# Relational attention over edges ordered by target and relation, in one pass for all relations; row look-ups in other phases

## The chip, the cores and the metric

One core of one Trainium2 chip runs the whole program in one launch. The metric is the device time of that launch in microseconds (us). All arrays are in the chip's memory when it starts. The engines named here are PE (TensorE), DVE (VectorE), ACT (ScalarE), POOL (GpSimd) and SP (SyncE, which only starts transfers); they have queues of their own and wait for each other through semaphores.

## The reference

A graph network of four layers over N = 50000 nodes with 128 channels and E = 25000 edges. Each layer's output is added to its input and normalized per node. Layer 0 is an attention for each of R = 4 relations with H = 8 heads, then an attention over the relations' results and the node itself:

```python
def rel_gat(W, a_s, a_d, b, mask):                  # one relation; vmapped over four
    x = (node_inp @ W).reshape(N, H, D)
    es = jnp.einsum('nhd,hd->nh', x, a_s)
    ed = jnp.einsum('nhd,hd->nh', x, a_d)
    logit = jax.nn.leaky_relu(es[src] + ed[dst], NEG_SLOPE)
    logit = jnp.where(mask[:, None], logit, -1e+30)
    mx = jnp.maximum(jax.ops.segment_max(logit, dst, num_segments=N), -1e+30)
    p = jnp.exp(logit - mx[dst]) * mask[:, None]
    den = jax.ops.segment_sum(p, dst, num_segments=N)
    alpha = p / jnp.where(den > 0, den, 1.0)[dst]
    out = jax.ops.segment_sum(alpha[..., None] * x[src], dst, num_segments=N)
    ...
h = gelu(rel_out) @ W_cross                         # per relation
S = node_inp @ W_self
ent = concatenate([S[None], h])                     # R + 1 candidates per node and head
alpha = softmax(leaky_relu(ls + ld), over the candidates that are present)
out = sum(alpha * ent) + bias_lang
```

Layer 1 weighs each edge's source row by a product of source and target, layer 2 has three rounds of two edge perceptrons (by a second edge type) with means per target, layer 3 two hypergraph convolutions. A node without edges takes part in the dense operations only.

## The kernel before

The edges are padded to EP = 25088, that is NC = 49 chunks of CH = 512 edges, each U = 4 tiles of P = 128. `graph_layers` (L2721) runs phases one after another; between two phases all engines meet.

`sort_edges` (L164) orders the edges by target and, a second time, by source: a counting loop of 49 steps, in which DVE makes one-hot rows of the keys' digits (L267, L268) and PE adds them, then a loop of 49 steps that computes each edge's place and in which POOL scatters the edge's record to it, 128 records at once (L436). `derive_orders` (L446) reads the ordered records and stores flags for each edge: whether it goes on a run of the same target (`run_d`), where a maximum must start again (`reset_d`), the relation (`rel_d`) and so on. `dense_pass` (L661) does the part of all layers that needs no edges, for 49 groups of nodes; POOL has three operations per group there (L818, L824, L830), DVE ten.

`relational_attention` (L2177) is layer 0. For each chunk POOL gathers source rows and target rows, and 12 more gathers per chunk look up small records of node numbers (`found_*`) for later phases. PE turns the rows to channels x edges. The logits of all relations and heads are 32 rows x 512 edges; DVE masks them by relation and gets the running maximum, the factors and the running sum by scans along the edges. Then the loop of `relation(r, ...)` runs for r = 0 to 3: PE spreads weight, factor and inverse of relation r from 8 rows to 128 channels (three matmuls in three bf16 parts each, L2334, L2335, L2338) and multiplies the source rows by `W_rel[r]` (L2333), DVE makes weight x row (L2578), the scan (L2581) and the product with the inverse (L2590); ACT applies Gelu (L2459), PE multiplies by `W_cross` (L2344) and gives the logits of the second attention (L2345). Every edge carries a result for each of the four relations this way; only the last edge of a target's run is right, and later phases take that row. The softmax over five candidates, the mixing (L2634, L2641) and the norm follow, one chunk later.

The order on each engine is written out by hand: `body` for one chunk, with the parts of neighbouring chunks between the four relations. The first three chunks and the last two are unrolled, the rest is a loop of two chunks. At the end the found row numbers are turned around for the reversed order, column by column (196 copies, L2714).

`count_runs` (L538) then counts each node's edges by scans along all edges and stores inverses. `edge_attention` (L1370) and `edge_perceptrons` (L1490) run three phases more over the chunks: POOL gathers four tiles of source rows per chunk (L152), DVE turns the rows of a target into a running value (L1222) and sums messages by scans (L1473). The helper `gather` (L151) issues one indirect transfer on POOL for 128 rows.

Of the kernel before, what the change touches and what calls it, by code (L numbers as in the profile page):

```python
# [31 lines left out]
P = 128  # L32
# [131 lines left out]
def sort_edges(nc, records, const, by_dst, by_src, node_rows):  # L164
# [4 lines left out]
    with Phase(nc, "sort") as ph:  # L169
# [3 lines left out]
        rec = ph.sb("rec", [P, NT, 4], I32)  # L173
        keyi, digit = two("keyi", [P, NT], I32), two("digit", [P, NT], I32)
        key, hi, lo = two("key", [P, NT]), two("hi", [P, NT]), two("lo", [P, NT])
        keys_of = two("keys_of", [P, CH], I32)
# [24 lines left out]
        s = {x: ph.sem(x) for x in ("loaded", "ones", "sentinel", "sent_out", "passed", "digits", "rows", "rows_T", "node", "node_out")}  # L201
# [6 lines left out]
        def _(sp):  # L208
# [17 lines left out]

            def position(g, first):
                for k in both:
                    if not first:
                        sp.wait_ge(s[f"rank{k}"], g)  # L230
                    sp.dma_start(keys_of[k][:], rows(const["dst_src"][k], g)).then_inc(s[f"keys_of{k}"], 16)
# [9 lines left out]
        def _(dve):  # L241
# [9 lines left out]
            for k in both:  # L251
                dve.tensor_copy(keyi[k][:], rec[:, :, k]).then_inc(s["digits"], 1)
                dve.wait_ge(s["digits"], 5 * k + 1)
                dve.tensor_copy(key[k][:], keyi[k][:])
                dve.tensor_scalar(digit[k][:], keyi[k][:], 7, None, ALU.arith_shift_right).then_inc(s["digits"], 1)
                dve.wait_ge(s["digits"], 5 * k + 2)
                dve.tensor_copy(hi[k][:], digit[k][:]).then_inc(s["digits"], 1)
                dve.wait_ge(s["digits"], 5 * k + 3)
                dve.tensor_scalar(digit[k][:], keyi[k][:], 127, None, ALU.bitwise_and).then_inc(s["digits"], 1)
                dve.wait_ge(s["digits"], 5 * k + 4)  # L260
                dve.tensor_copy(lo[k][:], digit[k][:]).then_inc(s["digits"], 1)
                dve.wait_ge(s["digits"], 5 * k + 5)
# [49 lines left out]
            for q in range(3):  # L312
# [3 lines left out]
                dve.tensor_copy(node[0:HI - 3 * P, 3, :, q], turned[0:HI - 3 * P, 3 * P:4 * P]).then_inc(s["node"], 1)  # L316

            def position(g, first):
# [4 lines left out]
                for k in both:  # L324
# [27 lines left out]
                    dve.tensor_copy(recst[k][:], rec[:, bass.ds(g * U, U), :])  # L352
# [5 lines left out]
        def _(pe):  # L358
            pe.wait_ge(s["loaded"], 16 * 8)

# [25 lines left out]
            pe.wait_ge(s["node"], 4)  # L386

# [43 lines left out]
        def _(pool):  # L431
            def position(g, first):
# [10 lines left out]

def derive_orders(nc, w, tables, flat):  # L446

    HB = RC // P
# [1727 lines left out]
def relational_attention(nc, w, tab, flat, att, kept, node_rows, rows_at):  # L2177

    RH = R * H
# [639 lines left out]
```

## Time and profile before

| | |
|---|---|
| median of 3 runs (7888.12 to 7900.89) | 7890.2 us |
| the profiled execution's own time | 7901.17 us |
| span of its trace | 7899.4 us |
| relational attention, start to end | 1657 to 3909 us |
| busy share of the span | PE 66%, DVE 69%, POOL 50%, ACT 26% |

### The profile page before, as it was taken

Reading aid. Unit: us, or ns where it says so; the run is one execution under the profiler, and the core shown is the slowest. Engines: PE = TensorE matmul, PEld = TensorE weight load, DVE = VectorE, ACT = ScalarE, POOL = GpSimd, SP = SyncE. Lnnn points to the kernel's source line nnn. Section 1 sums busy time; section 2 is a strip of 40 time slices with the busy share of each in tenths; the row PEclk is TensorE's granted clock in tenths of the full one; section 3 lists DMA queues with packets and bytes.
Section 4 is the critical chain, followed back from the end, with each engine's and each line's share of the span. In section 5 each row is a group of like instructions: output and inputs, shape, how many; then the busy total and the mean of one; then the engine's idle time right before and its main releaser. Section 6 shows DMA issues by size and latency. Waiting matters only on the chain. (4 is left out here: it accounts for less than half of the span.)

```text
span 7899.4 us, 87971 instructions
## 1 busy us (share of the span) xinstructions
PE 5216.6 (66%) x21252; PEld 3487.6 (44%) x21252; DVE 5417.5 (69%) x13262; ACT 2082.5 (26%) x3444; POOL 3979.5 (50%) x3679
## 2 busy tenths in 40 slices
PE   4666489958888888888535588787788653351111
PEld 1333255536666666666423344444555443251100
DVE  9888668858888888888778744444788734533333
ACT  0111156634444444444200122222111110120000
POOL 0555334445444444444134444343555576677777
PEclk9888799966666767676566799899889865555555
DMA  1111168821111111110134444444444368873333
GB/s 8 36 37 37 56 249 296 295 87 20 22 21 21 22 21 22 20 23 19 16 108 143 130 139 143 128 140 130 138 141 145 120 203 209 204 206 98 82 82 72
DMA packets 516557, 807.59 MB, mean 102 GB/s; under 512 B 201132, under 2 KB 211404, under 8 KB 516303
## 3 DMA queue, kind: packets, MB, share of 16 engines
q1 hardware_dynamic: 375309, 592.17, 24.0%
q0 software_dynamic: 112896, 162.60, 9.9%
q10 hardware_dynamic: 28224, 51.39, 1.7%
q8 instruction: 46, 0.75, 0.0%
q14 instruction: 82, 0.67, 0.0%
HBM read 525.15 MB, written 287.21 MB: 103 GB/s over the span
## 5 line engine op out<-in xcount | busy, mean ns | idle before, releaser
L2344 PE MATMUL l_ps_h<-l_wcross,l_g 128*128 128x128 f32 x1568 | 569.8, 452 | 63.5 <-ACT l_g L2459 63.5
L2344 PEld LDWEIGHTS l_ps_h<-l_wcross,l_g 128*128 128x128 f32 x1568 | 443.8, 328 | 135.4 <-ACT l_g L2459 76.5
L1804 PE MATMUL l3d_ps_src<-l3d_ident,l3d_src_tile 128*128 128x128 f32 x196 | 53.3, 427 | 648.4 <-DMA l3d_src_tile<-edge_tab,rows_at_sum_s 629.9
L1706 DVE SCALAR_TENSOR_TENSOR l_msg<-l_ps_m,l_eb,l_kind 64x512 f32<-64x512 f32 x147 | 109.0, 742 | 535.5 <-PE l_ps_m L1599 525.2
L2333 PE MATMUL l_ps_y<-l_src_T,l_wrel 128*128 128x512 f32 x392 | 351.3, 994 | 140.0 <-ACT l_parts_p L2416 140.0
L2345 PEld LDWEIGHTS l_ps_a<-att,l_g 128*128 128x128 f32 x1568 | 441.2, 329 | 0.0
L152 POOL DMA_INDIRECT l_found_src_d<-node_rows,l_look_index_src_d x196 | 185.5, 947 | 506.1 <-DMA l_look_index_dst_s<-f_dst_s 460.6
L152 POOL DMA_INDIRECT l_src_tile<-t_x,rows_at_last_r x196 | 218.3, 1114 | 438.9 <-POOLq L70 221.4
L436 POOL DMA_INDIRECT by_dst<-sort_recst,sort_pos x196 | 193.7, 988 | 482.6 <-DVE sort_pos L354 445.8
L2345 PE MATMUL l_ps_a<-att,l_g 128*128 128x8 f32 x1568 | 400.7, 328 | 0.0
L406 PE MATMUL sort_ps_look<-sort_place,sort_loT 128*128 128x391 f32 x784 | 354.1, 584 | 60.2 <-DVE sort_looked L344 60.1
L152 POOL DMA_INDIRECT l_src_tile<-t_h,rows_at_last_r x196 | 221.0, 1127 | 301.8 <-PE l_ps_src L1294 219.6
L152 POOL DMA_INDIRECT l_src_tile<-t_x,rows_at_first_d x196 | 221.4, 1129 | 297.3 <-PE l_ps_src L1294 217.0
L152 POOL DMA_INDIRECT l_dst_tile<-in_x,l_dst_index x196 | 288.9, 1474 | 162.0 <-DMA l_dst_index<-f_dst_d 116.3
L157 POOL DMA_INDIRECT out<-l_put_tile,l_put_index x196 | 214.2, 1093 | 273.3 <-DMA l_put_index<-f_put_d 206.1
L2443 ACT COPY l_ent<-l_ps_h 128x512 f32<-128x512 f32 x294 | 172.0, 585 | 678.9 <-PE l_ps_a L2345 581.8
L1610 PEld LDWEIGHTS l_ps_out<-l_n,l_hid 65*128 65x128 f32 x1176 | 312.1, 326 | 79.9 <-issue 60.9
L152 POOL DMA_INDIRECT l_src_tile<-in_x,l_src_index x196 | 186.3, 950 | 308.5 <-DMA l_src_index<-f_src_d 263.1
L1294 PE MATMUL l_ps_src<-l_ident,l_src_tile 128*128 128x128 f32 x784 | 154.8, 331 | 269.2 <-DMA l_src_tile<-t_x,rows_at_last_r 141.6
L1804 PEld LDWEIGHTS l3d_ps_src<-l3d_ident,l3d_src_tile 128*128 128x128 f32 x196 | 35.0, 217 | 666.5 <-issue 646.0
L2127 DVE TENSOR_TENSOR l3d_u<-l3d_ps_out,l3d_resb 128x512 f32<-128x512 f32 x49 | 33.9, 692 | 422.1 <-PE l3d_ps_out L2103 422.1
L1294 PEld LDWEIGHTS l_ps_src<-l_ident,l_src_tile 128*128 128x128 f32 x784 | 108.0, 167 | 455.0 <-issue 298.7
(423 smaller groups left out, 16501.1 us busy)
## 6 DMA issues: line engine op xcount, KB each, us to landing
t_x<-dense_x SPq DMA_DIRECT2D x147, 512.0 KB, 3.5
t_h<-dense_h SPq DMA_DIRECT2D x98, 512.0 KB, 4.0
sort_keys_of<-in_dst_src SPq DMA_DIRECT2D x98, 256.0 KB, 3.0
dense_x<-in_x SPq DMA_DIRECT2D x49, 512.0 KB, 5.4
out<-dense_x SPq DMA_DIRECT2D x49, 512.0 KB, 2.7
l_dst_tile<-t_x SPq DMA_DIRECT2D x98, 256.0 KB
l_dst_run<-f_run_r SPq DMA_DIRECT2D x98, 256.0 KB, 3.3
l_dst_run<-f_run_d SPq DMA_DIRECT2D x98, 256.0 KB, 3.4
```

The lines of the kernel that those rows point to most:

```text
L152: pool.indirect_dma_start(out=tile[:, u, :], out_offset=None, in_=table, in_offset=bass.IndirectOffsetOnAxis(ap=index[:, u:u + 1], axis=0) ...
L157: pool.indirect_dma_start(out=table, out_offset=bass.IndirectOffsetOnAxis(ap=index[:, u:u + 1], axis=0), in_=tile[:, u, :], in_offset=None ...
L406: pe.matmul(ps_look[k][j % 2][:, 0:HI], loT[k][:, j * P:(j + 1) * P], place[k][:], start=True, stop=True).then_inc(s[f"look{k}"], 1)
L436: pool.indirect_dma_start(out=ordered, out_offset=bass.IndirectOffsetOnAxis(ap=pos[k][:, j:j + 1], axis=0), in_=recst[k][:, j, :], in_offs ...
L1294: ins = pe.transpose(slot(self.ps, u), self.tile[b][:, u, :], ident[:])
L1610: ins = pe.matmul(ps_out[:, u * C:(u + 1) * C], slot(hid, u), n2[:], start=True, stop=not last)
L1706: dve.scalar_tensor_tensor(out=msg[:], in0=ps_m[0:64, :], scalar=eb2[:, 0:1], in1=kind[:], op0=ALU.add, op1=ALU.mult).then_inc(s["msg"], 1)
L1804: ins = pe.transpose(slot(ps, u), tile[:, u, :], ident[:])
L2333: pe.matmul(ps_y[:], wrel[:, r, :], T["src"][par][:], start=True, stop=True).then_inc(s[f"y_ps{r}"], 1)
L2344: pe.matmul(ps_h[:, u * C:(u + 1) * C], slot(g[r % 2], u), wcross[:], start=True, stop=True)
L2345: ins = pe.matmul(ps_lg[:, u, r + 1, :], slot(g[r % 2], u), att[:, 8 * H:9 * H], start=True, stop=True)
L2443: act.copy(ent[par][:, :, k, :], ps_h[:].rearrange("p (u c) -> p u c", u=U)).then_inc(done, 1)
```

## The change

1. In `sort_edges` the records are first put in the order of their relation (counts by DVE, 196 scatters by POOL from `rec` to `by_rel`), loaded again, and their digits are computed again; the later sort by target keeps that order inside a target. The keys that are compared are stored to `keys_flat` and read from there.
2. `derive_orders` also stores flags for runs of the same target and relation (`reset2_d`), one-hot rows of the relation, a row `skip_d` that excludes an edge which doesn't end such a run, and, by the new class `RunTotals`, the counts and inverses that `count_runs` gave. `count_runs` goes; the weights of nodes get a small phase `weigh_nodes` after the first edge perceptron.
3. The 12 look-up gathers per chunk leave `relational_attention`. The class `LookUp` does four per step in `dense_pass`, four per chunk in `edge_attention` and four per chunk in the first `edge_perceptrons`; its `fetch` issues `gather` on POOL. The found row numbers are reversed by two pairs of matmuls instead of 196 copies.
4. `relational_attention` is written anew. Since the edges of a target are ordered by relation, each edge computes only its own relation: four masked copies of the source rows (`xm`, one on DVE, three on POOL) go through four matmuls into one PSUM bank. The 8 heads x 16 blocks of an edge are held on 128 partitions x 128 columns, so groups of four small matmuls bring them there (`to_blocks`) and back (`from_blocks`). A second set of scans runs the softmax over the relations of a target. The program is unrolled: 53 rounds, each with five stages on chunks i, i-1, i-2, i-3 and i-4.

The core of the diff, from the new `relational_attention` (the old body is removed):

```diff
+            def to_blocks(out, terms, done):
+                for k, (weights, values) in enumerate(terms):
+                    for b in range(4):
+                        ins = pe.matmul(out[part(b), :], weights, cols(values, b), start=k == 0, stop=k == len(terms) - 1,
+                                        skip_group_check=True)
+                ins.then_inc(s[done], 1)
+            def from_blocks(out, weights, terms, done):
+                for k, values in enumerate(terms):
+                    for b in range(4):
+                        ins = pe.matmul(out[:, b, :], weights[part(b), :], values[part(b), :], start=k == 0,
+                                        stop=k == len(terms) - 1, skip_group_check=True)
+                ins.then_inc(s[done], 1)
```

PE in a round (waits left out but for the shared ones):

```diff
+                if live(c3):
+                    to_blocks(b_own, [(heads_b[:], skip[c3 % 2]), (lang_dst[:], dstT[c3 % 4]), (lang_cross[:], g[c3 % 2])], "ls")
+                    from_blocks(w_lp, spread_own, [own, own2], "lp")
+                if live(c2):
+                    pe.matmul(ps_y[:], brel3[:], is_rel[c2 % 2][:], start=True, stop=False, skip_group_check=True)
+                    for r in range(R):
+                        ins = pe.matmul(ps_y[:], wrel[:, r, :], xm[r][:], start=False, stop=r == R - 1, skip_group_check=True)
+                    to_blocks(b_den, [(pick[:], den[c2 % 2])], "den_ps")
+                if live(c4):
+                    pe.matmul(ps_h[:], wself[:], dstT[c4 % 4][:], start=True, stop=True).then_inc(s["S"], 1)
+                if live(c2):
+                    from_blocks(w_inv, spread_inv, [rd], "rdB")
+                if live(c1):
+                    turn(dst_tile, s_dst, c1, "dstT_ps")
+                    to_blocks(b_logit, [(att[:, 0:RH], srcT[c1 % 2]), (att[:, RH:2 * RH], dstT[c1 % 4])], "logit")
+                if live(c4):
+                    to_blocks(b_den2, [(pick[:], den2[c4 % 2]), (pick[:], w0)], "den2_ps")
+                if live(c1):
+                    from_blocks(w_l, spread_rel, [sel, sel2], "L_ps")
+                if live(c1 + 1):
+                    turn_src(c1 + 1)
+                if live(c4):
+                    from_blocks(w_inv2, spread_inv, [rd2], "rd2B")
+                if live(c3):
+                    pe.matmul(ps_h[:], wcross[:], g[c3 % 2][:], start=True, stop=True).then_inc(s["h"], 1)
+                if live(c4):
+                    for u in range(U):
+                        ins = pe.transpose(ps_y[:, u * C:(u + 1) * C], slot(out2, u), ident[:])
+                    ins.then_inc(s["o"], 1)
```

DVE in a round, in its order: `den2` scan, `u0`, `wh`, `num2` scan, `den` scan, four statistics, `mx2` scan, their four ends, `e2`, a carry, `xm0`, `py` = p x ps_y, `rd` (reciprocal, 128 x 128), `num` scan, `rstd`, `t0`, `shift`, `ro`, `tot`, `sel` (128 x 128), `rd2` (reciprocal), `mx` scan, `e`, `out2`, a carry. ACT: Exp for `wt`, `k2`, `p`, `w0`, the copy `srcT`, `own` and `own2`, Exp for `cc`, the copy `lpc`, Sqrt, the copy `dstT`, four normalizations, `sel2`, Gelu, the copy `lk`. POOL:

```diff
+            for i in range(ROUNDS):
+                if live(i + 2):
+                    fetch_src(i + 2)
+                if live(c3):
+                    pool.wait_ge(s["m2"], c3 + 1)
+                    pool.tensor_tensor(d3[:], mx2[c3 % 2][:, 0:CH], reset[c3 % 2][:], ALU.add).then_inc(s["d3"], 1)
+                    pool.tensor_tensor(d4[:], d3[:], mx2[c3 % 2][:, 1:CH + 1], ALU.subtract).then_inc(s["d4"], 1)
+                if live(i):
+                    for r in (1, 2, 3):
+                        ins = pool.tensor_tensor(xm[r][:], only[r][b][:], srcT[b][:], ALU.mult)
+                if live(i + 2):
+                    fetch_dst(i + 2)
+                if live(i):
+                    pool.wait_ge(s["m"], i + 1)
+                    pool.tensor_tensor(d1[:], mx[b][:, 0:CH], reset2[b][:], ALU.add).then_inc(s["d1"], 1)
+                    pool.tensor_tensor(d2[:], d1[:], mx[b][:, 1:CH + 1], ALU.subtract).then_inc(s["d2"], 1)
```

In the other phases:

```diff
+            gate(pool, s["rel_at"], 1, s["passed"])
+            for t in range(NT):
+                pool.indirect_dma_start(out=by_rel, out_offset=bass.IndirectOffsetOnAxis(ap=rel_at[:, t:t + 1], axis=0),
+                                        in_=rec[:, t, :], in_offset=None).then_inc(s["by_rel"], 16)
...
                     pool.tensor_tensor(x2[b][:], x1[b % 2][:], each_node(r1[b % 2]), ALU.mult).then_inc(s["x2"], 1)
+                    seen.fetch(pool, 4 * k, 2)
...
                     pool.tensor_tensor(u4[b][:], x3[b][:], each_row(b2c), ALU.add).then_inc(s["u4"], 1)
+                    seen.fetch(pool, 4 * k + 2, 2)
...
             stream.fetch(pool, i, s_passed)
+            if look_up and i:
+                look_up.fetch(pool, (i - 1) * U, U)
```

## Rows read from the trace of the kernel before

**Rows 1.** The page, busy time and share of the span of each engine.

```profile
PE 5216.6 (66%) x21252; PEld 3487.6 (44%) x21252; DVE 5417.5 (69%) x13262; ACT 2082.5 (26%) x3444; POOL 3979.5 (50%) x3679
```

**Rows 2.** Windows: PE, PEld, DVE, ACT, POOL busy us (count), clock, DMA.

```profile
933.00:960.00 27.00, 5.41 (x24) 5.10 (x24) 6.24 (x16) 2.08 (x6) 0.00 (x0) 0.50 0.51 151
960.00:1645.00 685.00, 566.71 (x4716) 374.19 (x4716) 516.91 (x721) 378.17 (x591) 301.26 (x147) 0.94 0.72 264
1657.00:3909.00 2252.00, 1881.34 (x6470) 1368.18 (x6470) 1926.05 (x4226) 1020.47 (x1620) 1053.07 (x980) 0.68 0.11 21
3908.50:4012.00 103.50, 0.00 (x0) 0.00 (x0) 66.50 (x26) 0.00 (x0) 0.00 (x0) 0.50 0.11 30
...
4481.00:5080.00 599.00, 483.11 (x1661) 268.91 (x1662) 267.38 (x396) 140.03 (x221) 259.66 (x232) 0.91 0.47 136
```

**Rows 3.** Source of L2578: ns min/median/max, first and last start.

```profile
L2578 DVE TENSOR_TENSOR l_py<-l_ps_p,l_y x196: 667/692/693, 1715.4 to 3866.3; 128x512 f32<-128x512 f32 x196
```

**Rows 4.** Groups by line, relational attention, DVE: busy us, mean ns, idle before.

```profile
L2581 DVE TENSOR_TENSOR_SCAN l_num<-l_ps_c,l_ncarry,l_py 128x512 f32<-128x512 f32 x196 | 251.4, 1283 | 6.9
...
L2567 DVE RECIPROCAL l_rdT<-l_dmax 128x128 f32<-128x128 f32 x49 | 46.7, 953 | 1.7
L633 DVE BATCH_NORM_STATS2 l_norm_stats<-l_u 128x6 f32<-128x128 f32 x196 | 42.8, 281 | 1.7
```

**Rows 5.** The same view and stretch, ACT.

```profile
L2459 ACT ACT_TABLE_LOAD x49 | 62.9, 1283 | 0.9
...
L2459 ACT ACTIVATE l_g<-l_ro,l_brel 128x512 f32<-128x512 f32 x196 | 141.7, 723 | 1.3 <-DVE l_ro L2590 0.7
```

**Rows 6.** The same view and stretch, PE.

```profile
L2344 PE MATMUL l_ps_h<-l_wcross,l_g 128*128 128x128 f32 x1568 | 569.8, 452 | 63.5 <-ACT l_g L2459 63.5
L2345 PE MATMUL l_ps_a<-att,l_g 128*128 128x8 f32 x1568 | 400.7, 328 | 0.0
L2333 PE MATMUL l_ps_y<-l_src_T,l_wrel 128*128 128x512 f32 x392 | 351.3, 994 | 140.0 <-ACT l_parts_p L2416 140.0
```

**Rows 7.** Timeline of the dense pass, PE: start us, us, line, records.

```profile
1299.77 1.73 PE L906 MATMUL dense_ps_u<-dense_wplus,dense_xT 128*128 128x128 f32 x14
1301.42 1.08 PE L863 MATMUL dense_ps_h<-dense_hid,dense_fold 64*64 64x512 f32 x4
```

**Rows 8.** Groups by line, dense pass, POOL and DVE.

```profile
L824 POOL TENSOR_TENSOR dense_u<-dense_x,dense_b2c 128x1024 f32<-128x1024 f32 x49 | 115.5, 2357 | 77.1 <-DVE dense_x L1060 77.1
...
L1060 DVE TENSOR_TENSOR dense_x<-dense_u,dense_r 128x1024 f32<-128x1024 f32 x49 | 77.4, 1579 | 3.1 <-DVE dense_r L1056 1.7
...
L1035 DVE TENSOR_TENSOR dense_x<-dense_ps_u,dense_r 128x1024 f32<-128x1024 f32 x49 | 59.9, 1223 | 0.4
```

**Rows 9.** Timeline of relational attention, POOL and DVE, from 2163 us.

```profile
2163.80 3.89 POOL L152 DMA_INDIRECT l_dst_tile<-in_x,l_dst_index  x1 [0.30 <-issue]
...
2163.85 3.03 DVE L2634 TENSOR_TENSOR l_mixed<-l_ent,l_alpha 128x640 f32<-128x640 f32 x4
```

**Rows 10.** Timeline of edge attention, POOL and DVE, from 4202 us.

```profile
4202.02 0.95 POOL L152 DMA_INDIRECT l_src_tile<-t_x,rows_at_last_r  x1 [3.85 <-PE l_ps_src L1294]
4202.38 1.28 DVE L1473 TENSOR_TENSOR_SCAN l_agg<-l_run,l_carry,l_msg 128x512 f32<-128x512 f32 x1
...
4205.40 1.28 DVE L1222 TENSOR_TENSOR_SCAN l_dst_T<-l_dst_run,l_dst_carry,l_dst_fresh 128x512 f32<-128x512 f32 x1
4205.97 1.47 POOL L152 DMA_INDIRECT l_src_tile<-t_x,rows_at_last_r  x1 [0.30 <-issue]
...
4206.80 0.69 DVE L1463 TENSOR_TENSOR l_prod<-l_src_T,l_dst_T 128x512 f32<-128x512 f32 x1
...
4211.28 0.94 POOL L152 DMA_INDIRECT l_src_tile<-t_x,rows_at_last_r  x1 [3.84 <-PE l_ps_src L1294]
```

**Rows 11.** Source of L436 and of L267: ns min/median/max, first and last start.

```profile
L436 POOL DMA_INDIRECT by_dst<-sort_recst,sort_pos x196: 952/958/1240, 206.9 to 920.5; - x196
...
L267 DVE TENSOR_SCALAR sort_lob<-sort_digits,sort_lo x784: 215/248/454, 23.3 to 907.9; 128x128 f16<-128x128 f16 x196
```

More of the change, by code:

```diff
@@ L250, in _ @@
             dve.wait_ge(s["ones"], 2)
[L251 to L262, printed above, removed]
+            dve.tensor_copy(rel[:], rec[:, :, 2]).then_inc(s["rel_step"], 1)
@@ L451, in derive_orders @@
     with Phase(nc, "orders") as ph:
[L452 removed]
+        s = {x: ph.sem(x) for x in ("loaded", "flip", "step", "ready", "stored", "half", "halves", "over", "reversed", "ones",
+                                    "capped", "inverse")}
         f, goes_on = {}, {}
@@ L831, in _ @@
             pool.wait_ge(s["ready"], 3)
-            rounds(pool, body)
+            seen.indices_in(pool)
+            for i in range(PAIRS + LAST):
+                body(i, i % B4)
         @block.tensor
@@ new lines, in relational_attention @@
+        relblk, reset2 = two("relblk", (P, P)), two("reset2")
+        only = [two(f"only{r}_") for r in range(R)]
+        is_rel = two("is_rel", (96, CH), BF16)
+        run, reset, skip = two("run"), two("reset"), two("skip", (1, CH), BF16)
+        srcT, dstT = two("srcT"), two("dstT", count=4)
+        sel, sel2, own, own2, rd, rd2 = (ph.sb(n, [P, P]) for n in ("sel", "sel2", "own", "own2", "rd", "rd2"))
+        lk, lpc, e, p, cc, py, ro, d1, d2 = (ph.sb(n, [P, CH]) for n in ("lk", "lpc", "e", "p", "cc", "py", "ro", "d1", "d2"))
@@ new lines, in relational_attention @@
+        e2, wt, k2, w0, wh, t0, tot, out2, d3, d4 = (ph.sb(n, [P, CH]) for n in (
+            "e2", "wt", "k2", "w0", "wh", "t0", "tot", "out2", "d3", "d4"))
+        xm = [ph.sb(f"xm{r}", [P, CH]) for r in range(R)]
+        mx, mx2 = two("mx", (P, CH + 1)), two("mx2", (P, CH + 1))
+        den, num, den2, num2, g = (two(n) for n in ("den", "num", "den2", "num2", "g"))
+        u0 = two("u0", (P, U, C))
+        stats, mv = ph.sb("stats", [P, U, 6]), ph.sb("mv", [P, U, 2])
+        root, rstd, shift = (ph.sb(n, [P, U]) for n in ("root", "rstd", "shift"))
@@ L2282, in _ @@
+            early(0)
+            sp.wait_ge(s["ready"], 1)
+            for i in range(ROUNDS):
+                if live(i):
+                    mid(i)
+                if live(i - 1):
+                    late(i - 1)
+                if live(i + 1):
+                    early(i + 1)
+                if live(i - 4):
+                    put.keep(sp, i - 4)
+            put.all_kept(sp)
         @block.gpsimd
         def _(pool):
-            def look_ups(c, first):
-                if not first:
-                    gate(pool, s["taken"], c, s["passed"])
-                gate(pool, s["look_index"], 48 * (c + 1), s["passed"])
-                for n in look_index:
-                    for u in range(U):
-                        gather(pool, found[n], node_rows, look_index[n], u, s["looked"])
```

1210 lines of the change are left out of this document (667 added, 543 removed), and 3 rows, old and new, of the table s.

## The prediction

> **What bounds the kernel now.** I read the page first, for the shares of the engines: no engine is busy throughout, DVE leads with 69% and PE follows with 66% [rows 1]. Such a mean hides stages with different limits, so the second view is the one by windows, cut at the phases [rows 2]. The phase of relational attention takes 2252.00 us of the 7899.4, more than any other; in it DVE is busy for 1926.05 us and PE for 1881.34, with the granted clock at 0.68, a mixture of its two levels (1.2 and 2.4 GHz). The third view is a single line by its source. L2578 runs four times a chunk, 196 times from 1715.4 to 3866.3 us [rows 3], so a chunk takes 4 x (3866.3 - 1715.4) / 195 = 44.1 us, of which DVE works 1926 / 49 = 39.3. So this phase is bound by DVE: the loop over four relations repeats a scan of 1283 ns [rows 4] and two products of 692 ns [rows 3] for each. This phase is the one that the change rewrites. In the other phases that it touches I read how much time POOL has left, since the change gives POOL more to do there.
>
> **Relational attention.** All relations of a chunk now go through one sequence. A round (one chunk in each of five pipeline stages) gives DVE six scans over 128 x 512, 6 x 1.28 = 7.7 us; ten products, sums or differences of that size, 10 x 0.69 = 6.9 [rows 3]; two reciprocals of 128 x 128, 2 x 0.95 = 1.9; four statistics, 4 x 0.28 = 1.1 [rows 4]; and nine small ones, by 0.16 each as an estimate from the statistics' row, 1.4. That is 19.0 us where 39.3 were.
>
> The rest of the round is waiting. (a) `ro` frees ACT's Gelu, and the copy `lk` for the next `mx` scan stands behind it on ACT: sel2 0.3, table load 1.28, Gelu 0.72 [rows 5], a copy of that size, put at 0.6, and hops end some 4.1 us after `ro`'s end, while DVE has only `tot`, `sel` and `rd2` (2.0) in between: 2.1 idle. (b) `out2` goes to PE, comes back as `u0`, and PE's `ls`, ACT's `own` and `cc` must be through before the `den` scan: about 4.5 against 3.9 of DVE's own work: 0.6. (c) `py` waits for `ps_y`: four f32 matmuls of 512 columns. In this phase one takes 351.3 / 196 = 1.79 us (two records each) [rows 6], so four take 7.2 at the level seen here; some 1.3 of it shows. (d) DVE's four operations with both inputs in SBUF can meet POOL's work: 1.0, see below. Together 19.0 + 2.1 + 0.6 + 1.3 + 1.0 = 24.0 us a round.
>
> PE's own sum must fit under that. Of its 52 small f32 matmuls (128 columns, 32-row or 32-column tiles) four are independent each time. The dense phase shows that independent tiles run side by side: seven matmuls of 128 columns take 1.73 us (14 records), 0.25 each, so two of 512 columns would take 2.0 one after the other; two such in quarter tiles take 1.08 [rows 7]. With that, 52 / 4 = 13 groups by 0.62 (the price of one in this phase, two lines' (569.8 + 400.7) over 2 x 784, two records each [rows 6]) are 8.1, to which come six wide ones, 10.7, and twelve transposes, about 5: 24 us at the lower level, half at the higher. PE therefore stands close behind, and no gain below 24 is taken from it.
>
> POOL has eight gathers a round, 0.94 + 0.30 = 1.25 us each, 10.0, and seven products of 128 x 512. No such product is in the trace; half of the 128 x 1024 ones gives 2357 / 2 = 1.18 us [rows 8] as the upper bound and DVE's 0.69 as the lower; I take 1.1, so 7.7. With 17.7 of 24 POOL is covered, if it isn't locked out. What does that is in the next rows: a gather that met four products with both inputs in SBUF took 3.89 us instead of 0.94, just until they were over [rows 9]. In the attention that follows, a gather took 1.47 and ended with L1463, again such a product; but beside the scans L1473 and L1222 (also from SBUF) gathers were not stretched [rows 10]. DVE loses too: L1060 takes 1579 ns, L1035, one input in PSUM, 1223 [rows 8]. So `e2`, `xm0`, `tot` and `e` (2.8 us) shut POOL out, giving 20.5 of 24, and four delays of about 0.3 (1579 - 1223 = 0.36) fall on DVE; that is term (d). The Trainium skill, "SBUF — State Buffer", section "Who interferes with whom", would count the scans as well: there a DVE instruction with two SBUF inputs contends with any GpSimd instruction that reads SBUF, and the loser blocks for the whole instruction. By that rule the round would be that of the second rival; the rows agree for the products and don't show it for the scans.
>
> The phase now starts 58 us ahead of its first product [rows 3] and ends 43 after the last. Of these 101 I keep 93 for start, filling and draining (an estimate: the tail's 196 tiny copies go, partly filled rounds come). 49 x 24 + 93 = 1269 us for 2252: -983.
>
> **Sorting.** The counting sort by relation adds some 10 us of small DVE work ahead, and then 196 scatters on POOL. A scatter of L436 takes 0.96 [rows 11], and the 0.30 between two gathers [rows 9] comes to it: 196 x 1.26 = 247 us. They run beside the counting loop, which starts at 23.3 and is over when the first scatter of the positions starts at 206.9. They can't begin before about 33 and so end at 280; then come the reload of the records, the second set of digits, four transposes and the store and reload of the keys, about 17. The positions start at 297 instead of 206: +91. Were half of the scatters stretched by DVE's copies, it would be +150; +60 is the lower end, if the turn is short.
>
> **Orders.** The phase takes 25 of the 27.00 us of its window, DVE only 6.24 [rows 2]: it is loads, a turn and stores. 15 more stores, seven scans and five reciprocals of 98 x 256 come to it: +28, between +10 and +45. The phase of run counts, 103.5 us [rows 2], goes: -103. The small phase for node weights that takes its place has two loads, a turn and a store, much like the orders: +22 (15 to 30).
>
> **Look-ups.** In the dense pass POOL is busy for 301.26 of 685.00 us [rows 2]; 196 gathers add 245, so they fit, but four stand in order ahead of `u4` and `x4` in each of 49 steps, and L824 already meets L1060: +25 with the tail of turns (0 to +80). In edge attention one chunk takes 4211.28 - 4202.02 = 9.26 us, and POOL is idle for 3.84 of it [rows 10]. Four more gathers take 5.0 and a last 0.3, so POOL sets the pace: 5.4 + 5.0 + 0.6 = 11.0, (11.0 - 9.26) x 49 = +85, between +40 and +110. In the first perceptron POOL has 259.66 of 599.00 us [rows 2]; 245 fit, what remains is the tail: +15 (0 to +50).
>
> **Sum.** -983 - 103 + 22 + 91 + 28 + 25 + 85 + 15 = -820. Against the profiled execution (7901.17) that is 7081; the median shown is 11 lower, so 7070.
>
> **Rivals.** *Short rounds.* If PE has the higher level in most of the round, (b) and (c) vanish and the round is about 20 us: 196 less, 6875. For it: the dense pass runs at 0.94; against it: this phase has 0.68 now [rows 2]. *POOL locked out.* If scans shut out POOL's products, 7.7 us are added to its 20.5: 28.2, with late `d2` and `d4` 29. 49 x 5 = +245: 7315. For it: seven of POOL's 15 operations a round are of a new kind that reads two tiles; against it: the gathers beside scans. *Slower: PE one after another.* If the four small tiles don't run side by side, 52 x 0.62 = 32.2, with 10.7, 5 and 1.4 of the rest 49.3 us a round; 49 x 25.3 = +1240: 8310. It decides from the round at which the phase loses what the other terms cost: (2252 - 163 - 93) / 49 = 40.7 us. For it: every group has its own semaphore step and shape, and the tiles are smaller than those seen; against it: the pair in [rows 7]. That the one pass is none can be left out: the rounds hold no loop over relations except in the four matmuls of `ps_y`.
>
> **Chances.** My forecast (rounds of 22 to 26.5) 0.55, short rounds 0.16, POOL locked out 0.20, one after another 0.04, and 0.05 for another round or a phase that grows by more than its bound. A difference of 0.2% (16 us) is about what a measurement of this kernel can tell from none; none of these cases comes near it, and slower are the fourth and a part of the fifth. The range takes the first three: from 6875 less the lower ends of sorting and look-ups to 7315 plus their upper ends, cut where a tenth lies outside on either side: 6820 to 7430.
>
> **What would show it.** Right: rounds of 24 us in the starts of the `num` scan, with DVE at about 0.8 of the phase; waits of the `mx` scan for `lk`; POOL's products at 1.1 us; the four small matmuls of a group starting together; the first scatter of the positions at about 300 us; 11.0 us a chunk in edge attention. Wrong: POOL's products at 2 us or more beside scans, or DVE waiting for `cc`, `k2` or `xm` (then POOL is the bound); PE busy without pause and groups of four at 2.5 us; an edge attention still at 9.3, or a dense pass that grows by more than 80.

## The result, and the profile after

The changed kernel takes 7077.18 us (median of 4 runs, 7048.9 to 7082.39), the kernel before 7889.16 us on the same chip (4 runs): ratio 0.8961, 95% interval 0.8936 to 0.8987. The forecast was 7070. The sum is close; several of its terms are not, and the round of relational attention is bound in another way than the forecast had it.

The page of the changed kernel, busy time and share of each engine, against [rows 1]: DVE and PE lose, POOL gains.

```profile
span 7047.1 us, 84844 instructions
## 1 busy us (share of the span) xinstructions
PE 4199.1 (60%) x21321; PEld 2577.5 (37%) x21321; DVE 4485.1 (64%) x10675; ACT 1662.7 (24%) x2854; POOL 4687.2 (67%) x4218
```

The windows of the changed kernel, cut at its phases (columns as in [rows 2]): orders, dense pass, relational attention, edge attention, first perceptron, node weights.

```profile
1043.50:1096.50 53.00, 6.14 (x27) 5.35 (x27) 28.39 (x68) 2.08 (x6) 0.41 (x1) 0.53 0.33 103
1096.50:1862.00 765.50, 593.15 (x4724) 385.66 (x4724) 596.33 (x727) 384.28 (x591) 526.30 (x343) 0.91 0.66 237
1877.00:3045.00 1168.00, 795.34 (x6518) 432.32 (x6517) 923.50 (x1539) 594.26 (x1030) 982.38 (x735) 0.74 0.38 115
3045.00:3556.00 511.00, 259.93 (x882) 179.24 (x882) 401.26 (x1034) 43.49 (x99) 372.05 (x392) 0.58 0.46 127
3556.00:4119.00 563.00, 436.38 (x1469) 238.32 (x1470) 239.78 (x353) 123.87 (x195) 421.88 (x392) 0.91 0.49 127
4119.00:4141.00 22.00, 1.17 (x5) 0.42 (x4) 5.94 (x15) 0.58 (x1) 0.00 (x0) 0.50 0.55 27
```

Each phase from the end of the one before to its own last record, in the two traces, gives what each term came to (us; orders end and the dense pass begins at the first load of the dense pass):

| part | forecast | measured |
|---|---|---|
| relational attention, 2252 to 1168 | -983 | -1084 |
| sorting | +91 | +117 |
| orders, 35 to 53 | +28 | +18 |
| run counts | -103 | -100 |
| node weights | +22 | +22 |
| dense pass, 681 to 766 | +25 | +85 |
| edge attention, 469 to 511 | +85 | +42 |
| first perceptron, 521 to 564 | +15 | +43 |
| all else | 0 | +5 |
| sum | -820 | -852 (spans 7899.4 to 7047.1) |

The traced execution of the changed kernel is the fastest of its four (7048.9 us), so its terms sum to more than the 812 us between the two medians.

The round is read from the starts of the `num` scan, as [rows 3] gave the chunk: (3009.4 - 1948.9) / 47 = 22.56 us, where the chunk took 44.1.

```profile
L2848 DVE TENSOR_TENSOR_SCAN l_num<-l_cc,l_num,l_py x48: 1183/1818/2045, 1948.9 to 3009.4; 128x512 f32<-128x512 f32 x48
```

What the round consists of, in groups by line (2000 to 2900 us, 40 rounds; columns as in [rows 4]). First DVE, then POOL.

```profile
L2848 DVE TENSOR_TENSOR_SCAN l_num<-l_cc,l_num,l_py 128x512 f32<-128x512 f32 x40 | 72.7, 1818 | 0.0
L2801 DVE TENSOR_TENSOR_SCAN l_num<-l_k,l_num,l_wh 128x512 f32<-128x512 f32 x40 | 72.1, 1801 | 1.4
L2887 DVE TENSOR_TENSOR_SCAN l_mx<-l_reset,l_mx,l_lk 128x512 f32<-128x512 f32 x40 | 51.4, 1286 | 33.6 <-ACT l_lk L2745 33.6
L2807 DVE TENSOR_TENSOR_SCAN l_den<-l_cc,l_den,l_p 128x512 f32<-128x512 f32 x40 | 51.3, 1284 | 65.5 <-ACT l_cc L2715 65.5
...
L2873 DVE TENSOR_TENSOR l_tot<-l_num,l_t 128x512 f32<-128x512 f32 x40 | 49.5, 1238 | 0.0
...
L2882 DVE RECIPROCAL l_rd<-l_ps_b 128x128 f32<-128x128 f32 x39 | 37.3, 957 | 50.1 <-PE l_ps_b L2600 50.1
```

```profile
L152 POOL DMA_INDIRECT l_src_tile<-in_x,l_src_at x160 | 209.7, 1310 | 42.7 <-issue 41.6
L152 POOL DMA_INDIRECT l_dst_tile<-in_x,l_dst_at x160 | 181.7, 1136 | 42.6 <-issue 40.0
L2572 POOL TENSOR_TENSOR l_xm<-l_only,l_srcT 128x512 f32<-128x512 f32 x118 | 163.9, 1414 | 0.0
L2582 POOL TENSOR_TENSOR l_d<-l_d,l_mx 128x512 f32<-128x512 f32 x40 | 76.0, 1899 | 3.1
L2566 POOL TENSOR_TENSOR l_d<-l_d,l_mx 128x512 f32<-128x512 f32 x40 | 75.9, 1898 | 3.1
```

The idle columns are the first thing to read. DVE waits in three places only: 65.5 / 40 = 1.64 us a round for `cc`, 1.28 for the sums that PE brings ahead of `rd2`, 0.84 for `lk`. POOL waits for nothing but the 0.3 us of issue between gathers. The second thing are the means: the two `num` scans take 1.8 us where the other scans take 1.28, and `tot` 1.24 where a sum of that size took 0.69. On this page POOL looks like the bound; the experiments say otherwise.

### The profile page after: what moved, and what is told of

It reads as the page before. It is cut to its first block and busy times, and to the rows that moved or that the text cites. A ratio compares the mean times of both kernels' runs of the same rounds, so it can differ in the third digit from the quotient of the medians.

```text
span 7047.1 us, 84844 instructions
## 1 busy us (share of the span) xinstructions
PE 4199.1 (60%) x21321; PEld 2577.5 (37%) x21321; DVE 4485.1 (64%) x10675; ACT 1662.7 (24%) x2854; POOL 4687.2 (67%) x4218
## 5 line engine op out<-in xcount | busy, mean ns | idle before, releaser
L152 POOL DMA_INDIRECT l_seen_found<-node_rows,l_seen_index x392 | 417.4, 1065 | 119.5 <-issue 106.7
L1833 PE MATMUL l_ps_out<-l_n,l_hid 65*128 65x128 f32 x1176 | 306.1, 385 | 2.3 <-ACT l_hid L1864 2.3
L152 POOL DMA_INDIRECT l_src_tile<-in_x,l_src_at x196 | 250.2, 1277 | 82.7 <-issue 50.8
L152 POOL DMA_INDIRECT l_src_tile<-t_h,rows_at_first_d x196 | 216.1, 1103 | 103.3 <-issue 58.8
L399 DVE CUSTOM_DVE_ANT_0 sort_hit<-sort_ps_look,sort_hib 128x391 f32<-128x391 f32 x392 | 219.9, 561 | 95.4 <-PE sort_ps_look L470 95.2
L1408 PE MATMUL l_ps_dst<-l_flip,l_dst_tile 128*128 128x128 f32 x1568 | 272.5, 331 | 0.3 <-DMA l_dst_tile<-t_h 0.3
L317 DVE TENSOR_SCALAR sort_hib<-sort_digits,sort_hi 128x392 f16<-128x392 f16 x784 | 269.5, 344 | 0.0
L421 PE MATMUL sort_ps_place<-sort_hib,sort_lob 128*128 128x391 f16 x784 | 225.9, 427 | 67.0 <-DVE sort_hib L317 66.9
L498 POOL DMA_INDIRECT by_rel<-sort_rec,sort_rel_at x196 | 196.0, 1000 | 94.4 <-issue 62.1
L152 POOL DMA_INDIRECT dense_seen_found<-node_rows,dense_seen_index x196 | 224.6, 1146 | 47.7 <-issue 40.4
```

Source lines behind the costliest of these rows:

```text
L152: pool.indirect_dma_start(out=tile[:, u, :], out_offset=None, in_=table, in_offset=bass.IndirectOffsetOnAxis(ap=index[:, u:u + 1], axis=0) ...
L317: ins = dve.tensor_scalar(hib[k][:, j, :], digits[:], hi[k][:, at], None, ALU.is_equal)
L399: dve.tensor_tensor_reduce(hit[j][:], ps_look[k][j % 2][:, 0:HI], hib[k][:, j, 0:HI], 1.0, 0.0, ALU.mult, ALU.add, looked[k][:, j:j + 1]). ...
L421: ins = pe.matmul(ps_place[k][:, 0:HI], lob[k][:, j, :], hib[k][:, j, 0:HI], start=start and j == 0, stop=stop, skip_group_check=True)
L498: pool.indirect_dma_start(out=by_rel, out_offset=bass.IndirectOffsetOnAxis(ap=rel_at[:, t:t + 1], axis=0), in_=rec[:, t, :], in_offset=Non ...
L1408: ins = pe.matmul(slot(self.ps, u), self.tile[:, U - 1 - u, :], flip[:], start=True, stop=True)
```

## The experiments

Three theories of the round. **P**: POOL's own work sets it, because POOL has no pauses. **D**: DVE's work and its waits for ACT and PE set it, as forecast. **L**: DVE sets it, but with what POOL's products add, because the two keep each other out of SBUF. For the dense pass **R** and **G** stand in the expectations. A run's round is always (last start - first start) / 47 of its `num` scan. Where one time is given, it is that of a single execution, with its profile. The two runs on the dense pass below leave relational attention as it is, and both have a round of 22.59 us; so a few tenths of a round can be told apart. Totals can't: the sort alone differs by 22 us between executions (last section).

**One more product on POOL.**

```diff
+                    pool.tensor_tensor(scratch[:], only[1][b][:], srcT[b][:], ALU.mult)
                     for r in (1, 2, 3):
                         ins = pool.tensor_tensor(xm[r][:], only[r][b][:], srcT[b][:], ALU.mult)
```

> One more product of 128 x 512 on POOL in each of the 49 rounds of relational attention, a copy of xm1 into a scratch tile; the output is the same. Theory P (POOL, busy for 179 of 200 us and with no waits but the 0.3 us between gathers, sets the round of 22.56 us): each round grows by the product's 1.27 us, to 23.8, and the total by 62 us. Theory D (DVE's work and its waits for ACT and PE set the round, as forecast, POOL has 2 to 3 us to spare): the round grows by less than 0.3 us, the total by less than 15.

7136.47 us, round 23.70, +1.14 for a product of 1.27. That speaks for P and against D, so far. The trace shows where DVE loses the time: `num2` takes 2484 ns instead of 1801, and the wait for `cc` is 75.6 / 38 = 1.99 us instead of 1.64.

**One more product on DVE.**

```diff
+                    dve.tensor_tensor(scratch[:], p[:], ps_y[:], ALU.mult)
                     dve.tensor_tensor(py[:], p[:], ps_y[:], ALU.mult).then_inc(s["py"], 1)
```

> One more product of 128 x 512 on DVE in each round, a copy of py (one input in PSUM) into a scratch tile, at the place of py; the output is the same. Theory P: DVE waits 3.9 us a round, 1.6 of it in front of the den scan for the factor that starts from POOL's d2, so the 0.68 us are taken out of waits and the round stays within 0.2 us of 22.56. Theory D: the product stands in DVE's chain and the round grows by 0.68 us, the total by 33.

7094.92 us, round 23.13, +0.57 of 0.68. That is D's number, not P's, but not D's way to it: the wait for `cc` is gone, `num`, `num2` and `tot` are stretched less or not at all, and instead `e2` takes 2415 ns (659 in the changed kernel), `den` 1645 (1274) and `xm0` 1510 (682). That the sum comes out near 0.68 is chance. Groups of this kernel, DVE:

```profile
L2832 DVE TENSOR_TENSOR l_e<-l_lpc,l_mx 128x512 f32<-128x512 f32 x39 | 94.2, 2415 | 0.0
L2788 DVE TENSOR_TENSOR_SCAN l_den<-l_k,l_den,l_wt 128x512 f32<-128x512 f32 x39 | 64.2, 1645 | 0.0
L2840 DVE TENSOR_TENSOR l_xm<-l_only,l_srcT 128x512 f32<-128x512 f32 x39 | 58.9, 1510 | 0.0
```

Work on either engine makes the round longer, though DVE has 3.8 us of waits in it. Neither P nor D explains both runs.

**d3 and d4 on DVE.**

```diff
-                    pool.tensor_tensor(d3[:], mx2[c3 % 2][:, 0:CH], reset[c3 % 2][:], ALU.add).then_inc(s["d3"], 1)
...
-                    pool.tensor_tensor(d4[:], d3[:], mx2[c3 % 2][:, 1:CH + 1], ALU.subtract).then_inc(s["d4"], 1)
...
+                    dve.tensor_tensor(d3[:], mx2[c3 % 2][:, 0:CH], reset[c3 % 2][:], ALU.add).then_inc(s["d3"], 1)
                     dve.tensor_tensor(e2[:], lpc[:], mx2[c3 % 2][:, 1:CH + 1], ALU.subtract).then_inc(s["e2"], 1)
...
+                    dve.tensor_tensor(d4[:], d3[:], mx2[c3 % 2][:, 1:CH + 1], ALU.subtract).then_inc(s["d4"], 1)
```

> The two differences d3 and d4 go from POOL to DVE. Theory P: POOL loses 1.28 + 1.86 = 3.1 us a round, DVE gains 1.4 and loses the 0.5 by which the num scan is stretched beside d4, 18.6 + 0.9 = 19.5 and some waits; the round falls to 20.5 (19.5 to 21.5) and the total by about 100 us. Theory D: the round grows by 0.9 us, the total by 45.

7193.85 us, round 25.04: longer, by more than the work added to DVE. P falls, since POOL now has pauses (below: 226.0 us of waits for `mx` in 36 rounds). The timeline of this kernel, DVE and POOL from 2299 us, shows what happened:

```profile
2300.13 4.83 DVE L2824 TENSOR_TENSOR l_d<-l_mx,l_reset 128x512 f32<-128x512 f32 x1
```

```profile
2299.12 1.56 POOL L152 DMA_INDIRECT l_src_tile<-in_x,l_src_at  x1 [0.30 <-issue]
2300.70 3.71 POOL L2565 TENSOR_TENSOR l_xm<-l_only,l_srcT 128x512 f32<-128x512 f32 x3
```

`d3`, 0.66 us of work with both inputs in SBUF, took 4.83: it ended 0.55 after POOL's third product in a row, as if it had begun only when POOL was through. Over the stretch it took 4029 ns on average, and POOL idled:

```profile
L2824 DVE TENSOR_TENSOR l_d<-l_mx,l_reset 128x512 f32<-128x512 f32 x36 | 145.0, 4029 | 0.0
```

```profile
L2572 POOL TENSOR_TENSOR l_d<-l_mx,l_reset 128x512 f32<-128x512 f32 x36 | 63.7, 1768 | 226.0 <-DVE l_mx L2883 226.0
```

**Target rows by plain transfers.** SP moves consecutive rows instead of looking them up.

```diff
-                fetch(dst_tile, dst_at, s_dst, c)
...
+                for u in range(U):
+                    sp.dma_start(dst_tile[c % DEEP_DST][:, u, :], tab["x"][c * CH + u * P:c * CH + (u + 1) * P, :]
+                                 ).then_inc(s_dst[c % DEEP_DST], 16)
```

> The four target-row gathers of a round are replaced by four plain transfers of consecutive rows that SP starts, so the look-up of target rows is left out; POOL loses four of its 15 instructions, 5.8 us a round. Theory P (POOL's own work sets the round): the round falls from 22.56 to DVE's pace, 20.0 (19 to 21). Theory L (DVE and POOL shut each other out of SBUF, products and scans with both inputs there against POOL's products, and the round is what is left after that): POOL gets pauses of 3 us or more ahead of d1, and the round falls by less, to about 21.5 (21 to 22.3), with at least one operation of DVE still stretched by over 0.5 us.

7037.66 us, of which nothing is gained in the round: 22.83, even 0.26 longer, although POOL lost a quarter of its work (busy for 621 us between 2000 and 2900 us, where it was 807). P is out. L had the pauses right (POOL waits 227.6 / 39 = 5.8 us a round) and the operations that stay stretched, but not the round: it forecast a gain of 1 us. Groups of this kernel, DVE and then POOL:

```profile
L2842 DVE TENSOR_TENSOR l_e<-l_lpc,l_mx 128x512 f32<-128x512 f32 x39 | 92.4, 2370 | 0.0
L2859 DVE TENSOR_TENSOR_SCAN l_num<-l_cc,l_num,l_py 128x512 f32<-128x512 f32 x39 | 79.3, 2034 | 0.0
L2798 DVE TENSOR_TENSOR_SCAN l_den<-l_k,l_den,l_wt 128x512 f32<-128x512 f32 x39 | 63.7, 1634 | 0.2 <-issue 0.2
L2850 DVE TENSOR_TENSOR l_xm<-l_only,l_srcT 128x512 f32<-128x512 f32 x39 | 58.1, 1489 | 0.0
```

```profile
L2590 POOL TENSOR_TENSOR l_d<-l_mx,l_reset 128x512 f32<-128x512 f32 x39 | 69.6, 1784 | 227.6 <-DVE l_mx L2898 227.6
```

The wait for `cc` is gone; in its place four of DVE's operations are stretched, by about 1.7, 0.75, 0.35 and 0.8 us, because POOL's products now come a few us earlier and meet others. What is saved in waiting is lost in being kept out.

**d1 and d2 on DVE** instead (the same edit, behind `e`).

> d1 and d2 go from POOL to DVE, behind e; d3, d4 and xm stay. POOL loses 3.2 us, DVE gains 1.4 and no longer waits 1.6 us for cc. Theory L: the num2 scan, 1.80 us beside d2, falls to 1.28, but num and tot stay stretched by d4 and xm; round 21.8 (21 to 22.5). Theory P: 20 (19.4 to 20.6). Theory D: 23.5 or more.

7088.13 us, round 23.34, between L's and D's numbers and outside both. `num2` fell to 1284 ns as L said, but `e2` rose to 1719, `xm0` to 1160 and `num` to 2042: the collisions moved.

**The same work in another order.** `d3` and `d4` on DVE as above, and POOL's `xm` behind the target gathers.

```diff
+                if live(i + 2):
+                    fetch_dst(i + 2)
                 if live(i):
                     pool.wait_ge(s["srcT"], i + 1)
...
-                if live(i + 2):
-                    fetch_dst(i + 2)
```

> d3 and d4 on DVE as in the run before that gave 25.04 us a round, and POOL's three products xm moved behind the target-row gathers, into the stretch where DVE reads PSUM or waits (sel, rd2). Theory L: d3 on DVE, 4.0 us on average there because three xm in a row kept it out, falls back under 1.5 us and the round to 21.5 (20.8 to 22.5), below the changed kernel's 22.56. Theory D (DVE's added 1.4 us make it long): the round stays above 23.5.

7065.59 us, round 22.11, where the run with the same instructions on the same engines in another order had 25.04. This pair settles it for L: 2.9 us of a round hang on which operations meet. Some 2.6 of them are stretches of DVE's operations (4.3 us a round there, 1.7 here), 0.4 is a shorter wait of `sel` for PE. `d3` is back at 0.66 us. `rd2`, which reads PSUM, runs beside `xm` there at 958 ns, where a reciprocal of that size took 953 [rows 4]; what is stretched are operations with both inputs in SBUF. In this trace well placed rounds take 20.9 us; in others POOL is early, and `shift`, 128 x 4 elements with both inputs in SBUF, takes 1.3 us more beside `xm` (1458 ns on average). A row of the timeline and a group of this kernel:

```profile
2316.81 0.66 DVE L2824 TENSOR_TENSOR l_d<-l_mx,l_reset 128x512 f32<-128x512 f32 x1
```

```profile
L2858 DVE SCALAR_TENSOR_TENSOR l_shift<-l_mv,l_rstd 128x4 f32<-128x4 f32 x40 | 58.3, 1458 | 0.0
```

**The dense pass: look-ups last.** In `dense_pass` the first operation behind ACT's root is `rr` = r0 x r0, 128 x 8 elements. The groups of the changed kernel show where +85 us came from; it took 166 ns before.

```profile
L1247 DVE TENSOR_TENSOR dense_x<-dense_u,dense_r 128x1024 f32<-128x1024 f32 x49 | 85.6, 1748 | 3.1 <-DVE dense_r L1243 1.7
L1219 DVE TENSOR_TENSOR dense_rr<-dense_r 128x8 f32<-128x8 f32 x49 | 82.5, 1684 | 1.7
```

Its timeline, DVE and POOL: `rr` ends when POOL's x4 does, 1508.20 + 0.84 against 1507.11 + 1.90.

```profile
1508.20 0.84 DVE L1219 TENSOR_TENSOR dense_rr<-dense_r 128x8 f32<-128x8 f32 x1
```

```profile
1507.11 1.90 POOL L1007 TENSOR_TENSOR dense_x<-dense_u,dense_r 128x1024 f32<-128x1024 f32 x1
```

```diff
-                    seen.fetch(pool, 4 * k, 2)
...
-                    seen.fetch(pool, 4 * k + 2, 2)
...
                     pool.tensor_tensor(x4[b][:], u4[b][:], each_node(r4[b]), ALU.mult).then_inc(s["x4"], 1)
+                if live(i, 1):
+                    seen.fetch(pool, 4 * (i - 1), 4)
```

> In the dense pass all four look-ups of a step stand behind x4 in POOL's order, instead of two behind x2 and two behind u4, so that x4 starts earlier. Theory R (what the look-ups cost there is that x4, 1.9 us late, now runs where DVE makes the tiny product rr of 128 x 8 from two inputs in SBUF, 1684 ns on average instead of 166): rr falls back below 400 ns and the pass from 766 to about 700 us. Theory G (the gathers themselves, their transfers and POOL's time, cost it): the pass stays within 15 us of 766.

7032.71 us; the pass 729 us, 37 less. `rr` is back at 195 ns, but x3 (L1247) rose to 2091: with four look-ups ahead of it x2 starts later and meets x3. R holds for `rr`, with part of the gain given back by the next collision.

**The dense pass: rr on ACT.**

```diff
-                    dve.tensor_tensor(rr[:], r0[:], r0[:], ALU.mult).then_inc(s["rr"], 1)
...
+                    act.activation(rr[:], r0[:], ACT.Square).then_inc(s["rr"], 1)
                     root("root1", v1, "v1", i - 1)
```

> In the dense pass rr = r0 x r0 is made by ACT (Square) instead of DVE; the look-ups stay where the change put them. Theory R (rr's wait for POOL's x4, 1.5 us in each of 49 steps, is most of the +85 us): the pass falls by 50 to 75 us from 766. Theory G (gathers as such): by less than 15; and if the wait only moves to the next operation of DVE with both inputs in SBUF, v1, that one goes from 0.15 to over 1 us.

7065.53 us; the pass 778 us, 12 longer: R's number is missed, and G's is met. `v1`, as small, isn't stretched (209 ns), but waits for ACT:

```profile
L1227 DVE TENSOR_TENSOR dense_v<-dense_rr,dense_ss 128x8 f32<-128x8 f32 x49 | 10.3, 209 | 70.3 <-ACT dense_rr L1147 70.3
```

So the 1.52 us a step by which `rr` was stretched became 1.43 us of waiting behind ACT's other work. The edit brought a wait of its own, so this run doesn't decide between R and G; the next does.

**Both orders.** `xm` waits for `tot`, with `d3` and `d4` on DVE; in the dense pass one look-up behind x2, one behind u4, two behind x4.

```diff
                     wait(pool, "y", i)
+                    wait(pool, "tot", i - 2)
                     for r in (1, 2, 3):
...
-                    seen.fetch(pool, 4 * k, 2)
+                    seen.fetch(pool, 4 * k, 1)
...
-                    seen.fetch(pool, 4 * k + 2, 2)
+                    seen.fetch(pool, 4 * k + 1, 1)
...
                     pool.tensor_tensor(x4[b][:], u4[b][:], each_node(r4[b]), ALU.mult).then_inc(s["x4"], 1)
+                    seen.fetch(pool, 4 * k + 2, 2)
```

> All work of the changed kernel, in another order, and two operations on another engine. In relational attention d3 and d4 are on DVE, and POOL's three xm wait for tot, so that they run where DVE reads PSUM or waits. Theory L: no operation of DVE is stretched by more than 0.5 us, the round is 20.9 us (20.6 to 21.6), as the well placed rounds of the run with xm behind the gathers, and the phase 1090 us instead of 1168. In the dense pass one look-up stands behind x2, one behind u4 and two behind x4, in POOL's pauses: rr stays at 0.2 us, x3 (L1247) at 1.6, and the pass 705 to 725 us long instead of 766. Together 130 us under the changed kernel, 6945 (6900 to 6990). Theory P or D: the round stays at 22 or more, and the total above 7000.

6912.86 us (5 runs, 6898.12 to 6929.16), ratio to the kernel before 0.8743 (0.8731 to 0.8755): faster than both. The round is (2879.8 - 1894.1) / 47 = 20.97 us, and its scans take their own time but for `den` (1639 ns for 1274) and, by a little, `mx` (1382 for 1286); `num` is L2846, `num2` L2796:

```profile
L2782 DVE TENSOR_TENSOR_SCAN l_den<-l_k,l_den,l_wt 128x512 f32<-128x512 f32 x40 | 65.6, 1639 | 0.0
...
L2796 DVE TENSOR_TENSOR_SCAN l_num<-l_k,l_num,l_wh 128x512 f32<-128x512 f32 x40 | 51.4, 1284 | 1.4
...
L2846 DVE TENSOR_TENSOR_SCAN l_num<-l_cc,l_num,l_py 128x512 f32<-128x512 f32 x41 | 48.6, 1184 | 0.0
```

The dense pass takes 686 us with all 196 look-ups in it, 5 more than before the change and less than the 705 to 725 that were expected; `rr` takes 167 ns there. So G is out: the gathers cost next to nothing once POOL's products meet no more of DVE's operations with both inputs in SBUF than before.

**The reload in the sort.**

```diff
+            dve.scalar_tensor_tensor(out=moved[2][:], in0=moved[1][:], scalar=float(NT), in1=moved[0][:],
+                                     op0=ALU.mult, op1=ALU.add).then_inc(s["rel_step"], 1)
...
-            sp.dma_start(recs[:], by_rel.rearrange("(t p) f -> p t f", p=P)).then_inc(s["recs"], 16)
+            sp.dma_start(recs[:], by_rel.rearrange("(p t) f -> p t f", p=P)).then_inc(s["recs"], 16)
```

> The run before (both orders changed) and one thing more, in the sort: the scatters by relation put record r at row (r mod 128) x 196 + r / 128, so that the reload reads 3136 bytes in one piece per partition instead of 196 pieces of 16. Theory: the 34 us between the last scatter by relation and the first one of the positions, where the forecast had 17, are 17 too long because the reload in 16-byte pieces takes 16.4 us; now it lands in about 4, the positions start some 10 us earlier (12 less 2 for seven small operations of DVE ahead of the scatters), and the total falls by 5 to 15 us. Rival: the 16 us are the wait for the last scatters to land, not the pieces; then the positions start 2 us later.

6884.65 us (5 runs, 6882.53 to 6904.05), ratio 0.8731 (0.8718 to 0.8743). The intervals of this and the run before overlap, so the total doesn't tell them apart; the trace does. The reload lands in 3.2 us instead of 16.4, and the gap ahead of the first position is 20.64 us. DMA issues, the changed kernel and then this one:

```profile
sort_recs<-by_rel SPq DMA_DIRECT2D x1, 392.0 KB, 16.4
```

```profile
sort_recs<-by_rel SPq DMA_DIRECT2D x1, 392.0 KB, 3.2
```

The small operations cost their 2 us, and the positions start at 312.8 instead of 324.7 in the changed kernel.

## Why the prediction was right, and where it was not

**The round** came out at 22.56 where the sum said 24.0, inside the stated 22 to 26.5, but the terms differ.

- DVE's own work, forecast 19.0, is 22.56 - 3.76 (waits) - 1.60 (stretches) = 17.2. The step that failed is the multiplication of counts by durations: records of neighbouring instructions overlap. The durations in the groups, without the stretches, add up to 18.7, so 1.5 of the 1.8 is overlap. In this timeline of the changed kernel they start 0.60 apart and last 0.68:

```profile
2306.69 0.68 DVE L2839 TENSOR_TENSOR l_xm<-l_only,l_srcT 128x512 f32<-128x512 f32 x1
2307.29 0.68 DVE L2843 TENSOR_TENSOR l_py<-l_p,l_ps_y 128x512 f32<-128x512 f32 x1
2307.89 0.95 DVE L2846 RECIPROCAL l_rd<-l_ps_b 128x128 f32<-128x128 f32 x1
```

- (a), 2.1 us of waiting for `lk`, came as 1.28 in front of `rd2` and 0.84 in front of `mx`: the sum is right, and most of it stands one operation earlier, because PE brings the second sums only after `sel`.
- (b), 0.6 for `cc`, was 1.64. The forecast counted ACT and PE there; the late one is POOL, which makes `d2` at the end of its order (2000 to 2900 us: us in total, times, longest):

```profile
ACT l_cc L2715 <- POOL l_d L2582: 118.2, 40, 3.5
```

- (c), 1.3 for `ps_y`, is 0. PE makes the four wide matmuls in 3.60 us, and `py` starts 3.1 us after their end. The forecast took all of PE at the lower level; the phase has 0.74. Groups of four small matmuls do run side by side, as the forecast put it: eight records in 0.43 us. So the rival with PE in sequence is out.

```profile
2300.59 3.60 PE L2637 MATMUL l_ps_y<-l_xm,l_wrel 128*128 128x512 f32 x8
2304.12 0.43 PE L2600 MATMUL l_ps_b<-l_den,l_pick 128*32 128x128 f32 x8
```

- (d), 1.0 for the shared access, was 1.60 (0.53 + 0.52 + 0.55), and it fell on two scans and `tot`. The forecast left scans out, because gathers beside scans were not stretched [rows 10]. That holds for the gathers of edge attention that met a scan alone (0.94 to 0.95 us in the changed kernel), not for all: in the first perceptron the 49 that ran past the scan L1423 into the copy behind it took 0.94 to 1.87, 1.39 on average. In [rows 9], too, the gather ended 0.81 us after the four products, not with them. POOL's products, which the trace before didn't show beside a scan, do stop scans. The Trainium skill, "SBUF — State Buffer", section "Who interferes with whom", has the rule that includes them, and here the traces agree: 1818 and 1284 ns for the same kind of scan with and without a product of POOL beside it. The rival built on that mechanism had its price wrong all the same: collisions are not a sum that POOL pays, the two engines share the loss (`d4` 1.90 us for 1.27, `num` 1.82 for 1.28), and how large it is depends on the order.
- POOL's products were put at 1.1 us, 1.18 at most; where they met nothing they took 1.27, and `d2` and `d4` 1.9. These 1.9 beside scans, and DVE's wait for `cc`, are two of the signs that the prediction named for POOL as the bound. They came, and the profile alone would have named POOL as well; one run with a quarter of POOL's work taken away showed that it is not the bound.
- The rival of short rounds had its sum wrong: without (b) and (c), 0.6 and 1.3, a round of 24.0 is 22.1, not 20. (c) did vanish; the round fell by that and by the overlap, while (b) and (d) came out larger.

**The phase's start and ends** were put at 93 us and are 1168 - 49 x 22.56 = 63.

**The dense pass** was the worst term, +85 for +25, above its upper bound of +80. The forecast looked at POOL's time and at L1060. The step that failed is the one that priced moved operations by what they take: the look-ups ahead of x4 move it by 1.9 us against DVE's order, onto a product of 128 x 8, and that costs 1.5 us in each of 49 steps, 74 in all. DVE has fourteen operations per group there, not the ten named above; `rr` is one of three with both inputs in SBUF.

**Sorting**, +117 for +91: the scatters started at 32.7 as said and took 257 us for 247, the turn 34 for 17. In source views of the changed kernel the first position starts at 324.7; the loop behind it is as long as before (713 us, [rows 11]).

```profile
L498 POOL DMA_INDIRECT by_rel<-sort_rec,sort_rel_at x196: 954/972/1633, 32.7 to 289.9; - x196
...
L505 POOL DMA_INDIRECT by_dst<-sort_recst,sort_pos x196: 952/958/1236, 324.7 to 1037.9; - x196
```

**Edge attention**, +42 for +85: POOL does set the pace, as forecast, but at 8 x 1.25 = 10.0 us a chunk instead of 11.0. With eight gathers in a row hardly one is stretched (timeline of POOL, the third look-up of two chunks, 9.99 us apart); the 0.5 that [rows 10] showed belonged to the old order.

```profile
3100.08 0.95 POOL L152 DMA_INDIRECT l_seen_found<-node_rows,l_seen_index  x1 [0.30 <-PE l_ps_src L1495]
...
3110.07 0.94 POOL L152 DMA_INDIRECT l_seen_found<-node_rows,l_seen_index  x1 [0.31 <-PE l_ps_src L1495]
```

**The first perceptron**, +43 for +15: the step that failed is that the look-ups fit. The window of the forecast [rows 2] runs to 5080 us, but the phase's last record ends at 4999; and the 245 us of look-ups hold the 0.30 us ahead of each gather, while the busy time that they were set against does not. With 196 x 0.30 = 59 for that, POOL had 221 + 59 + 245 = 525 us of work for a phase of 521. After the change it has no pauses but those 0.3 us, and its look-ups are stretched to 1186 ns on average (groups of POOL, 3575 to 4131 us, and a row of its timeline beside the scan L1423). That POOL sets the pace there is read from the trace only; no run tests it.

```profile
L152 POOL DMA_INDIRECT l_seen_found<-node_rows,l_seen_index x196 | 232.4, 1186 | 59.7 <-issue 57.9 <-PE l_ps_src L1495 1.8
L152 POOL DMA_INDIRECT l_src_tile<-t_x,rows_at_first_d x193 | 186.7, 967 | 58.8 <-issue 58.8
```

```profile
3804.32 1.87 POOL L152 DMA_INDIRECT l_seen_found<-node_rows,l_seen_index  x1 [0.30 <-issue]
```

So the total was met partly by luck: the errors of relational attention and of edge attention (-144) and those of sorting, dense pass and perceptron (+114) mostly cancel. The sign and the size of the large term came from the count of DVE's operations, and that held.

## What to carry to other kernels

Where work goes to POOL, don't ask only whether POOL has time: list DVE's operations with both inputs in SBUF, the tiny ones and the scans too, and place POOL's products where DVE reads PSUM or waits. An engine without pauses need not be the bound: take a part of its work away and see whether the stretch gets shorter. And when an operation is moved by 2 us, ask what it will meet there.

## What was not expected of the hardware

- The price of a collision is the other engine's time, not one's own: 128 x 8 elements took 1684 ns on average instead of 166, and three products of POOL in a row stretched a 0.66 us operation of DVE to 4.03 us on average. That operation's record begins 0.57 us ahead of the first of the three and ends 0.55 us after the last, so the one that begins first is not always let through first.
- Products of POOL and gathers differ: gathers give way (1.31 instead of 0.94 us), and DVE's scans run beside them at their 1.28 us; products stop scans.
- The sort falls into one of two rhythms. In the profiled execution of the changed kernel most scatters by relation took 0.97 us beside the counting loop (1000 ns on average over all), in that of the run with both orders 95 of the 196 took 1.27 (1118 on average), and the sort ended 22 us later. Of the eleven traces of the changed kernel and its variants four have the first rhythm and seven the second. It may be most of the spread between runs of the changed kernel (7048.9 to 7082.39), but only the fastest of them was profiled; what picks the rhythm stays open.
